# FFN 2's weights and layer 3's first inputs loaded during layer 2's attention; the norm and FFN 2 in one block, with layer 3's keys in its waits

## The edit

- FFN 2's weights, layer 3's weights and its first context are loaded during layer 2's attention, each into rows of that attention's bias buffer (`side_rows`) that its second sequence has used up. The zero rows of the keys are loaded there too. The buffer and the keys' rows are now kept to the end of the kernel.
- The norm ahead of FFN 2 and FFN 2 are one block. The slots' scaling, mean and bias stand between the norm's steps, one piece of layer 3's keys ahead of the norm's transpose, and the other two between the logits and the mixing products. ScalarE's tables are loaded by `warm` ahead of their uses.
- Ten of the twelve row copies of the first keys stay in FFN 2's block, the last two go into the projection's block. GpSimd makes layer 3's constants in FFN 2's block, ScalarE the bf16 identity.
- In layers 1, 2 and 3 the six products are interleaved over the rows (row i, i + 6, ...), so that 24 picking products of 96 rows replace 40 of 32 rows.
- In layer 0 half of the ring of scores lies in `xn_T`, its FFN weights are taken to the rows of layer 1's first keys, whose copies then wait for them (`W0.turned`), and TensorE repeats the mask's product 4 times in each of two places.

```diff
+        k.side = sb("side_rows", [128, HT * KEYS])
+        k.kx_all = sb("k_rows", [128, B, HT, KEYS_PADDED], BF16)
...
-            run_stage(k, lambda k, scope: cross_attention(k, scope, P2))
+            C = layer3_context(k)
+            run_stage(k, lambda k, scope: cross_attention(k, scope, P2, after=C))
         with ExitStack() as scope3:
-            C = layer3_context(k, scope3)
+            C.take(scope3)
...
+def pick_queries(pe, k, q, tile):
+
+    for t in range(HT):
+        for part in range(PARTS):
+            ins = pe.matmul(tile(t), k.pick[:, part, t].rearrange("p r i -> p (r i)"), q[part],
+                            start=(part == 0), stop=(part == PARTS - 1))
+    return ins
...
 def norm_vector_head(v, k, tiles, measured=False, meanwhile=None):
...
+    if meanwhile:
+        meanwhile()
     v.wait_ge(ln["rooted"], k.ln_calls + 1)
...
@@ layer 0, SyncE
+            sp.wait_ge(W0.turned, 4)
             P.sync_lay(sp, 0)
@@ layer 0, TensorE
+            def repeat_mask(n):
+
+                for _ in range(n):
+                    pe.matmul(ps[:, Y_BANK, 0:HT * S].rearrange("p (t s) -> p t s", s=S), ident16[:],
+                              causal16[:].unsqueeze(1).to_broadcast([128, HT, S]), start=True, stop=True)
...
@@ layer 2's attention, SyncE
                 P.load_mask_T(sp, 1)
+                after.load_zeros(sp)
+                for load, last in after.loads:
+                    sp.wait_ge(s_free, 2 * (HT + last + 1))
+                    load(sp)
...
@@ FFN 2
-    layer_norm(k, loads=loads, func=ACT.Gelu)
...
         @block.tensor
+            pe.wait_ge(C.pack_in, 16)
+            C.keys(pe, 0, 0)
             pe.wait_ge(s["scaled"], 1)
             pe.transpose(ps[:, 7, 0:SLOTS], slots[:], k.ident[0:SLOTS, 0:SLOTS]).then_inc(s["turned"], 1)
+            norm_tensor(pe, k, TILES, 0)
...
             ins.then_inc(s["logits_done"], 1)
-            pe.wait_ge(C.pack_in, 16)
-            C.keys(pe, 0, 0)
+            C.keys(pe, 0, 1)
+            C.keys(pe, 0, 2)
             pe.wait_ge(s["alpha_ready"], 1)
...
             ins.then_inc(s["gru_done"], 1)
-            C.keys(pe, 0, 1)
...
         @block.scalar
+            norm_scalar_root(act, k, TILES)
+            warm(act, k, ACT.Gelu)
+            C.move_keys(act, 0, 0)
+            C.round_keys(act, 0, 0, 0)
             act.wait_ge(s["h_done"], 1)
...
+            warm(act, k, ACT.Exp)
+            C.move_keys(act, 0, 1)
             act.wait_ge(s["shifted"], 1)
             act.activation(lg[:], lg[:], ACT.Exp).then_inc(s["exped"], 1)
...
+            C.round_keys(act, 0, 1, 1)
+            C.round_keys(act, 0, 1, 2)
+            warm(act, k, ACT.Sigmoid)
...
         @block.gpsimd
             for n in range(SETS3):
                 C.pad_keys(pool, n)
-            C.rest_keys(pool, 0, 0, 0)
...
+            C.tables_and_rests(pool)
         @block.sync
-            for part in range(PARTS):
+            for part in range(PARTS - 1):
                 C.lay_keys(sp, 0, part)
-    project_and_add(k, w["wo"], 6, w["bo"])
+    norm_counted(k, TILES)
+    project_and_add(k, w["wo"], 6, w["bo"], sync=lambda sp: C.lay_keys(sp, 0, PARTS - 1))
...
+    def tables_and_rests(pool):
+
+        do(pool.tensor_tensor(C.own_head[0:2 * HEADS], first, second, ALU.add))
+        for z in (C.own_head, C.minus_T):
+            do(pool.memset(z[2 * HEADS:4 * HEADS], 0.0))
+            do(pool.memset(z[4 * HEADS:], 0.0))
+        rest_keys(pool, 0, 0, 0)
+        do(pool.tensor_scalar(C.own_head[0:2 * HEADS], C.own_head[0:2 * HEADS], -1.0, None, ALU.mult))
+        for i in range(2):
+            for piece in range(1 - i, PIECES):
+                rest_keys(pool, 0, i, piece)
...
     def lay_keys(sp, n, part):
-                    sp.dma_start(kx[ROWS * i:ROWS * (i + 1), n % SETS3, h * HT // 2:(h + 1) * HT // 2, 0:KEYS],
+                    sp.dma_start(product_rows(kx, i)[:, n % SETS3, h * HT // 2:(h + 1) * HT // 2, 0:KEYS],
...
@@ layer 3, query preparation
-            do(v.tensor_copy(ident16[:], k.ident))
```

More of the change, by code:

```diff
@@ L304, in pick_rows, with product_rows @@
     pool.wait_ge(k.pick_done, 1)
-    for kind, block in ((0, 0), (0, 1), (1, 0), (2, 1)):
-        pool.tensor_copy(k.pick[:, kind, :, block, :].rearrange("p (h f) r -> p h f r", h=2),
-                      k.ident.rearrange("p (h r f) -> p h f r", h=2, f=HT // 2)).then_inc(k.pick_done, 1)
+    for part in range(PARTS):
+        own = [i for i, (q, _) in enumerate(PRODUCTS) if q == part]
+        for h in range(2):
+            tables = k.pick[:, part, h * HT // 2:(h + 1) * HT // 2, :, own[0]:own[-1] + 1]
+            pool.tensor_copy(tables, k.ident[:, h * 64:(h + 1) * 64].rearrange("p (r f) -> p f r", f=HT // 2).unsqueeze(
+                3).to_broadcast(tables.shape)).then_inc(k.pick_done, 1)
+def pick_queries(pe, k, q, tile):
+    for t in range(HT):
+        for part in range(PARTS):
+            ins = pe.matmul(tile(t), k.pick[:, part, t].rearrange("p r i -> p (r i)"), q[part],
+                            start=(part == 0), stop=(part == PARTS - 1))
+    return ins
+def product_rows(rows, i):
+    return rows[i:len(PRODUCTS) * 2 * HD:len(PRODUCTS)]
 def keep_clock(pe, k, bank, n):
-    table = k.pick[:].rearrange("p i t a r -> p (i t a r)")
+    table = k.pick[:].rearrange("p i t r j -> p (i t r j)")
     for _ in range(n):
@@ L430, in own_banks, with project_and_add @@
     return banks(ps, first, TILES)
-def project_and_add(k, w, gate, bias=None, tiles=TILES):
+def project_and_add(k, w, gate, bias=None, tiles=TILES, sync=None):
     out, n = k.proj, k.proj_calls
@@ L439, in project_and_add, with _ @@
     with k.nc.Block() as block:
+        if sync:
+            @block.sync
+            def _(sp):
+                sync(sp)
         @block.tensor
@@ L485, in layer0_attention @@
     ident16, causal16 = later_parts[:, 0:128], later_parts[:, 128:128 + S]
-    sc = k.sb("scores0", [128, RING, HT, S], scope=scope)
+    sc_rows = k.sb("scores0", [128, RING // 2, HT, S], scope=scope)
+    sc_late = k.xnT[:].rearrange("p (r t s) -> p r t s", t=HT, s=S)
+    sc = [sc_rows[:, n] for n in range(RING // 2)] + [sc_late[:, n] for n in range(RING // 2)]
     pT = room.take(2 * HT * 128).rearrange("p (i t n) -> p i t n", i=2, t=HT)
@@ L645, in turn @@
                     for t in range(4):
-                        ins = pe.transpose(ps[0:S, T_BANK + a, t * 128:(t + 1) * 128], sc[:, b % RING, 4 * a + t, :], k.ident)
+                        ins = pe.transpose(ps[0:S, T_BANK + a, t * 128:(t + 1) * 128], sc[b % RING][:, 4 * a + t, :], k.ident)
                     ins.then_inc(p_turned, 1)
@@ L672, in _ @@
             pe.wait_ge(rows_zero, 2)
+            repeat_mask(4)
+            for n in (USERS - 2, USERS - 1):
+                pe.wait_ge(*emptied_up_to(n))
             for i in range(B_ALL + PROJECT_LAG):
@@ L675, in _ @@
                     scores(i)
+                if i == TURN_LAG:
+                    repeat_mask(4)
                 if 0 <= i - TURN_LAG < B_ALL:
@@ L727, in exp @@
                 act.wait_ge(shifted, b + 1)
-                act.activation(sc[:, b % RING], sc[:, b % RING], ACT.Exp).then_inc(exped, 1)
+                act.activation(sc[b % RING], sc[b % RING], ACT.Exp).then_inc(exped, 1)
             def move(b):
@@ L800, in shift @@
                 v.wait_ge(max_done, b + 1)
-                v.tensor_tensor(sc[:, b % RING], bank, top[:, b % 2, :].unsqueeze(2).to_broadcast([128, HT, S]),
+                v.tensor_tensor(sc[b % RING], bank, top[:, b % 2, :].unsqueeze(2).to_broadcast([128, HT, S]),
                                 ALU.subtract).then_inc(shifted, 1)
@@ L1564, in queries_tensor @@
             keep_clock(pe, k, 7, 5)
-        tile = lambda t: ps[:, Q_BANK + t // (HT // 2), t % (HT // 2) * TOK:(t % (HT // 2) + 1) * TOK]
+        tile = lambda t: ps[0:QK_ROWS, Q_BANK + t // (HT // 2), t % (HT // 2) * TOK:(t % (HT // 2) + 1) * TOK]
         pe.wait_ge(q_rest, 2)
[L1567 to L1577, removed]
+        pick_queries(pe, k, q, tile).then_inc(q_picked, 1)
         if not biased:
@@ L2199, in layer2_ffn @@
     nc, ps = k.nc, k.ps
-    pack, w = load_pack(k, scope, "l2f")
+    w = C.l2f_w
     BS = B * SLOTS
@@ L2270, in _ @@
                 ins.then_inc(s["gru_done"], 1)
-            C.keys(pe, 0, 2)
             pe.wait_ge(s["new_ready"], 1)
@@ L2289, in _ @@
                            bias=hbias[:, 0:1]).then_inc(s["h_ready"], 1)
+            warm(act, k, ACT.Exp)
+            C.move_keys(act, 0, 1)
             act.wait_ge(s["shifted"], 1)
             act.activation(lg[:], lg[:], ACT.Exp).then_inc(s["exped"], 1)
-            C.move_keys(act, 0, 0)
-            C.round_keys(act, 0, 0, 0)
+            C.round_keys(act, 0, 0, 1)
+            C.move_keys(act, 0, 2)
+            C.round_keys(act, 0, 0, 2)
+            C.round_keys(act, 0, 1, 0)
             act.wait_ge(s["alpha_turned"], 1)
@@ L2304, in _ @@
```

(85 more changed lines are left out.)

58 lines of the change are left out of this document (23 added, 35 removed).

## The computation

```python
# layer 2, feed-forward: 64 slots, the 8 best of each token
S = slot_init * slot_scale; slot_mean = S.mean(slots)
h = gelu(concat(x, slot_mean) @ w1.T + b1)
route_logits = (h @ w2.T + b2) / (abs(tau) + 0.1)
topk_vals, topk_idx = top_k(route_logits, 8); alpha = scatter(softmax(topk_vals))
gi = (alpha.T @ x) / (alpha.sum(tokens) + 1e-8)
gx = gi @ gru_wih.T + gru_bih; gh = S @ gru_whh.T + gru_bhh
r = sigmoid(xr + hr); z = sigmoid(xz + hz); n = tanh(xn + r * hn)
S_new = (1 - z) * n + z * S
out = (alpha @ (S_new @ wv.T + bv)) @ wo.T + bo
# layer 3, cross attention: two sets of keys and values from one context
Qp = Q @ Wq + bq
K1p = K1 @ Wk1 + bk1; K2p = K2 @ Wk2 + bk2
V1p = K1p @ Wv1 + bv1; V2p = K2p @ Wv2 + bv2
A = softmax(Q_ @ concat(K1p, K2p).T / sqrt(128), axis=queries)
out = layernorm(Q_ + A @ concat(V1p, V2p)); out = layernorm(out + relu(out @ Wo + bo))
# each stage: x = x + tanh(gate) * stage(layernorm(x))
```

## The kernel as it stood

| | |
|---|---|
| median of 3 runs | 560.0 us (558.61 to 575.55) |
| profiled execution, own time | 559.56 us |
| its span, core 2 | 557.6 us |
| spans of the eight cores | 544.8 to 557.6 us |
| busy share of the span | PE 77%, PEld 49%, DVE 71%, ACT 50%, POOL 34% |
| granted TensorE clock, mean of each core | 0.823 to 0.836 |
| DMA | 44.84 MB, mean 80 GB/s |

### Profiler output for the unedited kernel

The page is one execution under the profiler, slowest core; times in us unless marked ns, Lnnn a source line. Parts: engine busy times, 40 slices in busy tenths (PEclk is TensorE's granted clock), DMA queues, the critical chain, the costliest instruction groups (busy, mean ns, idle before and its releaser), DMA issues. The chain is left out here.

```text
span 557.6 us, 10452 instructions; the slowest of 8 cores (544.8 to 557.6 us)
## 1 busy us (share of the span) xinstructions
PE 428.3 (77%) x3965; PEld 275.9 (49%) x3968; DVE 394.2 (71%) x906; ACT 280.0 (50%) x489; POOL 191.2 (34%) x211
## 2 busy tenths in 40 slices
PE   8899999998687888846537999925359678888824
PEld 3446866753234756636524877714245334454311
DVE  2575577887768878966768767534256978999954
ACT  3436145444328867742034978622427566546611
POOL 4228123620005405300310010000355899868810
PEclk9888678887788888987765999965757999999975
DMA  8603940296000293409993000038594997590000
GB/s 227 169 1 52 120 80 2 35 126 169 1 1 2 73 121 50 125 2 276 221 180 77 2 25 2 1 104 195 70 124 98 117 112 78 70 99 2 2 0 5
DMA packets 14398, 44.84 MB, mean 80 GB/s; under 512 B 2554, under 2 KB 2794, under 8 KB 14236
## 3 DMA queue, kind: packets, MB, share of 16 engines
q1 hardware_dynamic: 14348, 44.18, 45.1%
HBM read 25.10 MB, written 0.06 MB: 45 GB/s over the span
## 5 line engine op out<-in xcount | busy, mean ns | idle before, releaser
L2851 DVE TENSOR_REDUCE top<-ps 125x16 f32<-125x896 f32 x48 | 52.0, 1084 | 11.2 <-PE ps L2768 11.2
L2829 ACT ACTIVATE probs<-ps 125x896 f32<-125x896 f32 x48 | 43.9, 914 | 31.9 <-PE ps L2784 31.7
L2904 POOL TENSOR_TENSOR folded<-probs 125x448 f32<-125x448 f32 x48 | 54.4, 1132 | 7.3 <-ACT probs L2829 6.2
L2784 PE MATMUL ps<-own_head,minus_top_T 128*128 128x448 bf16 x96 | 26.6, 358 | 7.5 <-ACT minus_top_T L2821 7.5
L854 POOL TENSOR_TENSOR scores<-scores,inverse 128x448 f32<-128x448 f32 x16 | 15.7, 984 | 45.0 <-DVE inverse L811 44.9
L2768 PEld LDWEIGHTS ps<-q_blocks,k_rows 128*128 128x128 bf16 x384 | 24.0, 100 | 13.6 <-DMA k_rows<-k_parts 3.7
L1894 DVE CUSTOM_DVE_ANT_0 parts_region<-ps,l2a_fside,l2a_row_floor 112x1000 f32<-112x1000 f32 x16 | 20.1, 1259 | 14.3 <-PE ps L1700 14.1
L2768 PE MATMUL ps<-q_blocks,k_rows 128*128 128x112 bf16 x384 | 27.5, 216 | 3.2 <-DMA k_rows<-k_parts 3.0
L391 ACT ACT_TABLE_LOAD x16 | 20.5, 1283 | 18.3 <-PEq L1663 11.1
L1818 ACT ACTIVATE l1a_probs_T<-ps 125x448 f32<-125x448 f32 x48 | 23.4, 546 | 12.4 <-PE ps L1715 12.2
L728 ACT ACTIVATE scores<-scores 128x448 f32<-128x448 f32 x16 | 9.2, 577 | 40.3 <-DVE scores L801 40.3
(11 more groups left out here) (423 smaller groups left out, 1152.6 us busy)
## 6 DMA issues: line engine op xcount, KB each, us to landing
k_rows<-parts_region SPq DMA_DIRECT2D x48, 187.5 KB, 15.6
k_rows<-k_parts SPq DMA_DIRECT2D x48, 187.5 KB, 9.6
l2a_fside<-in_fside SPq DMA_DIRECT2D x5, 656.2 KB, 19.0
experts<-in_experts SPq DMA_DIRECT2D x8, 384.0 KB, 9.4
parts_region<-in_ctxT SPq DMA_DIRECT2D x4, 750.0 KB, 12.3
l2a_fside<-in_fside SPq DMA_DIRECT2D x1, 1968.8 KB, 10.8
k_rows<-in_pack_l1a SPq DMA_DIRECT2D x2, 752.0 KB, 17.1
ctx<-in_ctxT SPq DMA_DIRECT2D x2, 750.0 KB, 9.8
```

The lines of the kernel that those rows point to most:

```text
L2784: ins = pe.matmul(heads(pair_of(m)[:, a, :]), minus_T[:, m % SLOTS_S].rearrange("p a n -> p (a n)"), own_head[:, a * HEADS // 2:(a + 1) * ...
L2829: act.activation(pr[:, m % RING, :].rearrange("p (a n) -> p a n", a=2), pair_of(m)[0:CH], ACT.Exp).then_inc(exped, 1)
L2851: v.tensor_reduce(top[:, m % FOLD_RING, :].rearrange("p (a h) -> p a h", a=2), pair_of(m)[0:CH].rearrange("p a (h q) -> p a h q", q=S), X, ...
L2904: pool.tensor_tensor(folded[:, m % FOLD_RING, :].rearrange("p (h q) -> p h q", h=HEADS), z[:, :, 0:S // 2], z[:, :, S // 2:S], ALU.add).th ...
```

## A guess before measuring

The prediction took a chain of small steps around FFN 2, with engines idle and none bound by its work, as the limit; 14 us before FFN 2's projection + 2 + 1 = 17 us gave 543 us, range 537 to 551.

## Timing with the edit

Faster: a run takes 3.0% less time than it did.

The changed kernel takes 541.36 us (median of 4 runs, 540.95 to 541.76) against 559.31 us (median of 4, one run more than above), a ratio of 0.9695 with a 95% interval of 0.9666 to 0.9724. All ratios, and the medians of the last experiment, leave out the executions in which the cores of one die ran over 1% longer than those of the other at a lower granted clock, such as one of 575.55 us of the kernel before. The profiled execution took 541.61 us; its slowest core is core 7 with a span of 539.8 us, and the eight cores lie within 537.2 to 539.8 us, where before they lay within 544.8 to 557.6 us.

The account below looks back on a forecast made before the run.

Parts of the forecast that it names:

- The weights: FFN 2's start: with its pack loaded early, slots, mean and bias fit into the norm's waits; activation 5 us earlier.
- The piece of keys ahead of the norm's transpose: FFN 2, TensorE: one piece of layer 3's keys now stands ahead of the norm's transpose and costs about 1 us.
- The keys and the tables: FFN 2, activation to sigmoid: all key pieces run while the top-8 is found; 14.6 us become 9 to 10, 5 us.
- SyncE off the path: FFN 2's end: ten row copies issued before FFN 2 ends, two beside the projection, so the projection starts sooner: 4 us.
- Layer 3's start: Up to layer 3's first scores: cast and constants leave, rows land early (1.87 us wait), 24 picking products for 40: 2 us.
- The later stages keep their lengths: After layer 3's first scores: the later stages, its loop among them, were to take as long as before.
- The picking of layers 1 and 2: Layers 1 and 2: the same picking as in layer 3 gives 1 us together.
- the changes in layer 0: Layer 0: the repeated masks and the new wait ahead of layer 1's row copies were counted as nothing.
- the faster row copies carry the gain: Experiments' rival: stacking rows again loses 8 us or more; interleaved rows alone gain 9 us or more; no chance given.
- The forecast's way to be slower: Layer 1's late row copies reach its attention late and GpSimd's constants delay keys' remainders: 566 us; over 2% slower 0.02.

Follow-up runs that it names:

- the last experiment: The changed kernel with GpSimd's constants made again in layer 3's query block, against the changed kernel on one chip: 543.87 us against 542.32, ratios 0.9749 and 0.9711.

## Review

### Why the prediction was right in its total and wrong in several of its steps

The forecast was 543 us (537 to 551), 17 us less, made of 14 us up to FFN 2's projection, 2 us up to layer 3's first scores and 1 us in the picking of layers 1 and 2. It took 541.4 us. The main cause is FFN 2's chain of small steps: from the projection of layer 2's attention to that of FFN 2, the slowest core needed 37.2 us before and 25.6 after, 11.6 of the 17.8 us by which the span of the slowest core fell. The largest part comes from the loads that now lie ahead of FFN 2, then 3 us from the order of layer 3's keys among its products.

**The weights, 5 us earlier: as forecast.** The activation came 11.71 us after the projection of layer 2's attention, and now comes 6.71 us after it. With the loads back at FFN 2's start and the keys in their old places, VectorE waited 3.9 us for the weights and TensorE 5.9 us for the context, and FFN 2 took 30.3 to 36.4 us; with only the keys in their old places and the loads early it took 28.1 to 28.6. The early loads, with the slots' work in the norm's waits, are thus worth 8 us of this stretch on the slowest core, and 6.4 us of 559.3 by the ratios of the two kernels (0.9845 and 0.9730). Half of the 8 us is spread, as the median core has only 4: loads issued by eight cores together land at different times, and the slowest core decides. The forecast was made from the slowest core, which is why it fitted; on the median core FFN 2 fell from 34.0 to 25.6 us, 3 us less than on the slowest. The piece of keys ahead of the norm's transpose, forecast at 1 us, cost the activation nothing: it comes after 6.7 us with and without it.

**The keys and the tables, 5 us: 3.5 measured.** From the activation to the sigmoid 14.56 us became 11.07. The step that was mis-sized is VectorE's chain, which the forecast took at its old lengths. GpSimd now works beside it. One row of the kernel before, then two of the changed kernel, in which VectorE and GpSimd cover the same time:

```profile
382.30 0.22 DVE L2346 TENSOR_TENSOR slot_logits<-slot_logits,ln_stat 112x64 f32<-112x64 f32 x1
...
377.08 1.14 POOL L2658 TENSOR_TENSOR side_rows<-side_rows,k_parts 128x500 f32<-128x500 f32 x1 [0.93 <-ACT k_parts L2651]
377.17 1.13 DVE L2379 TENSOR_TENSOR slot_logits<-slot_logits,ln_stat 112x64 f32<-112x64 f32 x1
```

VectorE's step took 0.22 us before and ends with GpSimd's. Five steps of VectorE up to the sigmoid stretched, to 0.70 to 1.43 us. With GpSimd's constants moved out of FFN 2, the three steps beside them took 0.24, 0.34 and 0.25 us again and the one beside the keys' remainder (what is left of the float32 keys after their first bf16 part, GpSimd's work) 1.06. From the activation to the mixing products' inputs the chain took 6.2 us for 4.5: two stretched steps are 1.4 us of that, and 0.4 us are the exponential, which found ScalarE moving keys. The Trainium skill, SBUF — State Buffer, section "Who interferes with whom", states that VectorE and GpSimd share one pair of ports, exclusively and for a whole instruction, and that VectorE takes it for a step with two SBUF inputs or a copy or tensor_scalar in a two-port mode. Most rows agree: four of the five steps end within 0.15 us of the end of a GpSimd instruction, and a tensor_tensor that reads one input from PSUM kept its 0.35 us beside a remainder. The fifth does not fit "whole". It ended 1.5 us before the GpSimd instruction that had begun ahead of it:

```profile
373.71 2.45 POOL L2599 TENSOR_SCALAR own_head<-own_head 32x896 bf16<-32x896 bf16 x1
...
373.98 0.70 DVE L2367 TENSOR_SCALAR slot_logits<-slot_logits,slot_tau 112x64 f32<-112x64 f32 x1
```

Here the measurement decides: a step of VectorE beside GpSimd can end before GpSimd's instruction does.

**SyncE off the path, 4 us: 3.1.** From the sigmoid to the projection 10.93 us became 7.80. FFN 2's block now ends with VectorE's move of the first values, at 391.12, and no longer with the twelve issues of row copies. The order of the keys is what makes that possible: with the pieces in their old places the projection waited 3.3 us for the block's end again, and FFN 2 took 28.1 to 28.6 us instead of 25.6.

**Layer 3's start, 2 us: 1.5, and by another cause than the one named.** The forecast counted 1.87 us of waiting for the key rows. The kernel before with only the interleaved rows had no such wait, and its first scores were as late, 14.1 us after the projection: they waited 1.69 us for the end of the block, in which GpSimd's constants end last. Only moving them helped, 12.7 us with them in FFN 2 and 14.15 without. Nor did 24 picking products beat 40. Each took 0.30 us, but the 40 products of 32 rows were through in 1.7 us, one per 42 ns, the 24 of 96 rows in 2.44 us, one per 100 ns, both at a granted clock of 0.50.

**"The later stages keep their lengths": wrong, 3.8 us.** Layer 3's loop fell from 124.26 to 120.50 us on the slowest core, from 122.62 to 120.53 in the median. Two things are in it. One is the clock: these rows of the windows view give the granted clock in the next to last figures, 0.53 in the loop's first 6 us before, 1.00 after, that is about 1.2 GHz and 2.4 GHz.

```profile
418.20:424.20 6.00, 5.99 (x25) 3.13 (x26) 3.07 (x4) 2.55 (x6) 1.13 (x1) 0.53 0.11 41
```

```profile
404.10:410.10 6.00, 5.49 (x38) 2.83 (x39) 5.18 (x6) 4.93 (x10) 2.33 (x3) 1.00 0.01 4
```

In the kernel before with only the interleaved rows, seven cores had 1.00 there and a loop of 120.4 to 120.6 us, the eighth 0.72 and 121.8. With the constants back in layer 3 of the changed kernel, the only difference, all eight had 0.68 to 0.72 and 121.5 to 121.9. So a start of the loop at 0.7 costs 1.0 to 1.4 us. The other is the rows, worth 0.7 to 1.3 us at the same clock: core 3 of the kernel before had 1.00 and a loop of 121.2 us, for 120.5, and cores 0, 4 and 6 had 0.72 and 122.6 to 122.8, for 121.5 to 121.9. With the rows stacked again in the changed kernel the loop was 0.5 us longer in the median and 3 us on the worst core. The four cores of the kernel before that began at 0.51 to 0.54 took 122.6 to 124.3, so of the slowest core's 3.8 us 1 to 2 stay unsplit; its wait of 1.12 us for rows inside the loop is among them.

**The picking of layers 1 and 2, 1 us, and the changes in layer 0, nothing: two missed terms that cancel.** Up to the projection of layer 2's attention the slowest core gained 0.9 us, the median core nothing (364.4 us both). The picking can't be a gain, as it became slower in layer 3. Layer 0 did gain: the last norm of its attention came at 126.6 to 127.2 us, for 127.5 to 132.8 before, 2.3 us in the median. The interleaved rows have a part in that, as layer 1's row copies are issued in layer 0: with the rows stacked again in the changed kernel this norm came at 119.9 to 128.4 us, and at 114.2 to 117.1 in two kernels with interleaved rows on the same chip (one profiled execution each). The repeated masks may have another: the kernel before with only the interleaved rows, which repeats none, had it there at 115.0 to 122.2. They were not tried alone. Layer 1's attention then took 93.8 us (median) for 92.4; why stays open.

So the mechanism of FFN 2 was right, but that the total came within 2 us was luck, as two errors cancelled: FFN 2 gave 11.6 us up to its projection, not 14, and the loop gave 3.8 us that nobody had counted. The rival that the faster row copies carry the gain is refuted: alone, with the new picking, they gave a ratio of 0.992 (0.987 to 0.997), 4 us and a quarter of the gain, and left FFN 2 at 31.0 to 35.4 us. The forecast's way to be slower, in which late rows and late remainders cost more than is saved, didn't occur.

### What to carry to other kernels

In a stretch where every engine is idle, follow the chain and move its inputs (loads, tables, constants) to the stage before; when all cores issue the same loads together, count the wait of the slowest core, as early loads remove the spread as well. An end of a block has several causes at once: before a wait is counted as gain, look for the engine that ends next, here GpSimd's constants, which held the first scores to within 0.2 us of where a DMA had held them. Work given to an idle GpSimd isn't free for VectorE beside it, so put it beside products or beside steps of VectorE that read PSUM. And ask of slow copies what else runs while they fill the DMA engines: here the stacked rows cost little in the stage for which they were looked at, and more two layers earlier.

### What the runs showed of the hardware

- **Where a copy's rows lie doubles its rate.** Copies within SBUF to 16 neighbouring partitions moved 93 to 139 GB/s with all DMA engines shown busy, and landed after 10.4 us; to 16 partitions spaced by 6, mostly 196 to 284 GB/s and 3.5 us. The Trainium skill, SBUF — State Buffer, section "Door 1: The DMA port swizzle", states that the rate depends on how many of 16 ports the partitions reach, and gives 104 GB/s for 4 ports. By its map, an estimate, the neighbours reach 4 ports and the spaced ones 13 or 14. The trace agrees with the first figure; what bounds the second, no run here shows.
- **Narrow products overlap.** Of products with 32 output rows, spread over three groups of output rows, 40 went through in 1.7 us, one per 42 ns; of products with 96 rows 24 in 2.44 us, one per 100 ns. Each was 0.30 us long, at a granted clock of 0.50.
- **VectorE's steps stretch beside GpSimd's.** A tensor_tensor of 0.22 us with both inputs in SBUF took 1.13 us beside a GpSimd tensor_tensor of 1.14 us, and a tensor_scalar of 0.28 us took 1.43 beside one of 1.67 us.
- **The same loads are not the same on all cores.** FFN 2's weights, issued with the norm, kept VectorE waiting 2.3 to 2.4 us on cores 0, 3, 4 and 7 and 4.4 to 5.8 us on cores 1, 2, 5 and 6; the context kept TensorE 2.0 us on core 3 and 7.4 us on core 6. Which cores are late changes: with the loads put back in the changed kernel, on another chip, it was cores 0, 3 and 4.
